# A gated convolution of a fused two-layer kernel: half-paired products, a ScalarE copy out of PSUM, and a contraction on two engines

**Profiler page.** The page is one execution under the profiler, slowest core; times in us unless marked ns, Lnnn a source line. Parts: engine busy times, 40 slices in busy tenths (PEclk is TensorE's granted clock), DMA queues, the critical chain, the costliest instruction groups (busy, mean ns, idle before and its releaser), DMA issues.

```text
span 862.9 us, 18972 instructions
## 1 busy us (share of the span) xinstructions
PE 723.1 (84%) x5819; PEld 453.8 (53%) x5820; DVE 589.6 (68%) x1224; ACT 404.2 (47%) x768; POOL 279.4 (32%) x265
## 2 busy tenths in 40 slices
PE   3188889989989579978999999999966999747775
PEld 2156656666666445545666666656533444424443
DVE  5489889888897685533333333326688999988996
ACT  3057667767778344424555655543312000025664
POOL 2724333333344007600000000025485577013331
PEclk9599999999999579989999999999987999858999
DMA  9633223222320004411111111134210010000001
GB/s 304 235 105 98 71 80 103 72 74 85 89 65 3 20 9 159 138 38 35 52 61 55 55 61 49 61 133 143 67 30 6 20 30 19 0 0 7 25 24 44
DMA packets 47152, 58.75 MB, mean 68 GB/s; under 512 B 6659, under 2 KB 40195, under 8 KB 46853
## 3 DMA queue, kind: packets, MB, share of 16 engines
q1 hardware_dynamic: 44036, 49.81, 18.7%
q0 software_dynamic: 3072, 8.39, 3.0%
HBM read 36.42 MB, written 16.52 MB: 61 GB/s over the span
## 4 chain that ended last, share of the span: by engine, by line
PE 57%; DVE 21%; issue 11%; ACT 5%; DVEq 2%; SPq 1%; DMA 1%; ACTq 0%; POOL 0%; POOLq 0%
PE ps L1618 9%; PE ps L1490 6%; PE ps L1491 6%; PE ps L1492 6%; PE ps L1547 5%; PE ps L1548 4%; PE ps L1549 4%; DVE smax L1024 3%; PE ps L1559 2%; PE ps L1403 2%; PE ps L1419 1%; DVE plo L1019 1%; PE ps L1421 1%; PE ps L1434 1%; PE ps L1435 1%
## 5 line engine op out<-in xcount | busy, mean ns | idle before, releaser
L1143 DVE SCALAR_TENSOR_TENSOR act<-ps,sil 128x512 f32<-128x512 f32 x71 | 49.0, 690 | 139.6 <-ACT sil L826 139.1
L665 POOL TENSOR_TENSOR plo<-probs,phi 128x512 f16<-128x512 f32 x64 | 77.3, 1208 | 141.1 <-ACT probs L802 139.2
L714 POOL DMA_INDIRECT xnorm<-y_rows,pos x32 | 30.4, 949 | 238.0 <-DMA y_rows<-ys 212.7
L799 ACT ACTIVATE phi<-ps 128x512 f16<-128x512 f32 x128 | 77.1, 603 | 46.1 <-PE ps L1435 44.8
L1024 DVE TENSOR_REDUCE smax<-ps 128x4 f32<-128x512 f32 x128 | 86.2, 680 | 14.6 <-PE ps L1421 14.3
L826 ACT ACTIVATE sil<-ps 128x512 f32<-128x512 f32 x71 | 42.4, 597 | 114.0 <-PE ps L1549 64.3
L1618 PE MATMUL ps<-kv,toep 128*128 128x512 f32 x192 | 84.6, 603 | 9.0 <-DVEq L411 8.3
L802 ACT ACTIVATE probs<-ps 128x512 f32<-128x512 f32 x128 | 76.7, 599 | 1.4 <-POOL plo L665 1.4
L1147 DVE TENSOR_TENSOR alo<-act,ahi 128x512 f16<-128x512 f32 x71 | 52.8, 744 | 30.5 <-ACT ahi L832 30.5
L832 ACT ACTIVATE ahi<-act 128x512 f16<-128x512 f32 x71 | 44.7, 629 | 52.5 <-DVE act L1143 52.5
L1419 PE MATMUL ps<-mqk,c 128*128 128x512 f16 x128 | 51.1, 399 | 21.4 <-issue 16.7
(11 more groups left out here) (241 smaller groups left out, 2027.4 us busy)
## 6 DMA issues: line engine op xcount, KB each, us to landing
wstage<-in_experts SPq DMA_DIRECT2D x32, 384.0 KB, 3.2
xs<-x_rows SPq DMA_DIRECT2D x39, 128.0 KB, 2.0
y_rows<-ys SPq DMA_DIRECT2D x39, 128.0 KB, 1.7
x_rows<-zeros SPq DMA_DIRECT2D x3, 1280.0 KB, 13.3
wstage<-in_experts SPq DMA_DIRECT2D x16, 192.0 KB, 2.4
ctxT<-in_ctxT SPq DMA_DIRECT2D x8, 256.0 KB, 2.5
qst<-qhi SPq DMA_DIRECT2D x16, 128.0 KB
kT<-in_ctxT SPq DMA_DIRECT2D x1, 2048.0 KB
```

Of the source, the lines that this page charges most:

```text
L665: pool.tensor_tensor(plo[:, tr % 4, :], probs[:, tr % 2, :], phi[:, tr % 4, :], ALU.subtract).then_inc(plo_ready[0], 1)
L799: a.activation(phi[:, tr % 4, :], ps[:, 2 + tr % 2, :], ACT.Exp, scale=SCALE)
```

**Timings so far.**

| what | value |
|---|---|
| median of 3 runs | 862.13 us (861.2 to 865.69) |
| the profiled execution's own time | 864.82 us |
| its span in the profile | 862.9 us |
| mean granted TensorE clock | 0.932 of full speed |
| TensorE busy (matmuls) | 723.1 us, 84% |
| VectorE busy | 589.6 us, 68% |
| ScalarE busy | 404.2 us, 47% |
| GpSimd busy | 279.4 us, 32% |
| last gather of the experts' stage issued | 631.6 us |
| first convolution matmul | 652.5 us |
| all heads but the first: start of the matmuls on the chain | 668.1 us |
| last sum of the convolution begins | 748.8 us |

**Reference program.**

```python
def _L1_xattn_ref(k, v, q, ssm_kernel, D, head_dim):
    ...
    kv = jnp.einsum('bhil,bhjl->bijhl', k_, v_)
    kv_f = jnp.fft.rfft(kv, n=fft_size)
    kernel_f = jnp.fft.rfft(ssm_kernel, n=fft_size)
    y = jnp.fft.irfft(kv_f * kernel_f, n=fft_size)[..., :L]
    out = y + kv * D[None, None, None, :, None]
    out = jnp.einsum('bijhl,bhil->bjhl', out, q_)
    ...
x = x + jnp.tanh(g_xattn[1]) * _L1_xattn_ref(ctx_2048, ctx_2048, _layernorm(x, axis=-1), L1_xattn_ssm_kernel, L1_xattn_D, 8)
```

**Modification.** A head's 64 products of channels i and j are symmetric. Now 48 of them are made and convolved: all j with the low four i, and the high four j with the high four i. ScalarE copies the convolved columns from PSUM to SBUF in three instructions a piece, the middle one transposed, and so restores 8 by 8. VectorE multiplies the first piece of a head by the query, GpSimd the second; VectorE sums both. Eight heads of `kv` and Toeplitz blocks are buffered for four; the first eight are made between the gathers, from the fifth tile on. The skip diagonal is made for each head, and the loops of the stage are unrolled.

```diff
@@ -45,7 +45,10 @@
 LCH = (NE - EARLY) * EW // (SHG * CH)
 YBUF = 4
 LH = 16
-KVBUF = 4
+KVBUF = 8
+YSB = 4
+HH = HD // 2
+PAIRED = HD * HH + HH * HH
 F2 = 512
 XS, WS, AS = 32.0, 256.0, 16.0
 BS = 128.0
...
 
         kT = conv("kT", [P, KC, B, S], F32)
-        qT = conv("qT", [P, KC, B, S], F32)
-        kv = [conv(f"kv{i}", [P, KC, B, HD, HD], F32) for i in range(KVBUF)]
+        kv = [conv(f"kv{i}", [P, KC, B, PAIRED], F32) for i in range(KVBUF)]
         toep = [conv(f"toep{i}", [P, D], F32) for i in range(KVBUF)]
         skip = conv("skip", [P, LH], F32)
-        diag = conv("diag", [P, LH, P], F32)
-        yq = [conv(f"yq{i}", [P, B * HD, HD], F32) for i in range(2)]
+        diag = conv("diag", [P, 2, P], F32)
+        ysb = [conv(f"ysb{i}", [P, B, HD, HD], F32) for i in range(YSB)]
         had = conv("had", [P, F2 // P, F2], F16)
         ffn_at = rest_at
         xq = ffn("xq", [P, B, D], F32)
         oT = ffn("oT", [P, KC, B, S], F32)
+        qT = ffn("qT", [P, KC, B, S], F32)
...
             for k in range(KVBUF):
                 load_kernel(k, k)
             meet(sp, experts_done)
 
-            with sp.Fori(0, LH // KVBUF - 1) as i:
-                for k in range(KVBUF):
-                    sp.wait_ge(y_full, KC * KVBUF * i + KC * (k + 1))
-                    load_kernel(KVBUF * i + (k + KVBUF), k)
+            for h in range(KVBUF, LH):
+                sp.wait_ge(y_full, KC * (h - KVBUF + 1))
+                load_kernel(h, h % KVBUF)
             meet(sp, conv_done)
 
 
...
+            def products(h):
+                k = h % KVBUF
+                if h >= KVBUF:
+                    pool.wait_ge(y_full, KC * (h - KVBUF + 1))
+                pool.wait_ge(toep_loaded[k], 16 * (h // KVBUF + 1))
+                k0 = toep[k][:, 0:P]
+                pool.tensor_scalar(diag[:, h % 2, :], ident, skip[:, h:h + 1], None, ALU.mult).then_inc(diag_ready, 1)
+                for c in range(KC):
+                    lo, hi = (kT[:, c, :, h * HD + i * HH:h * HD + (i + 1) * HH] for i in range(2))
+                    both = kT[:, c, :, h * HD:(h + 1) * HD]
+                    pool.tensor_tensor(kv[k][:, c, :, 0:HD * HH].rearrange("p b (j i) -> p b j i", j=HD), both.unsqueeze(3).to_broadcast([P, B, HD, HH]),
+                                       lo.unsqueeze(2).to_broadcast([P, B, HD, HH]), ALU.mult)
+                    pool.tensor_tensor(kv[k][:, c, :, HD * HH:].rearrange("p b (j i) -> p b j i", j=HH), hi.unsqueeze(3).to_broadcast([P, B, HH, HH]),
+                                                hi.unsqueeze(2).to_broadcast([P, B, HH, HH]), ALU.mult)
+                pool.wait_ge(diag_ready, h + 1)
+                pool.tensor_tensor(k0, k0, diag[:, h % 2, :], ALU.add).then_inc(kv_ready, 1)
+
             for b in range(B):
                 if b >= YBUF:
                     pool.wait_ge(combined, b - YBUF + 1)
                 for y, pos in ((y1, pos1), (y2, pos2)):
                     pool.indirect_dma_start(y[b % YBUF], None, y_rows, bass.IndirectOffsetOnAxis(ap=pos[:, b:b + 1], axis=0)).then_inc(gathered[b % YBUF], 16)
-
-
-            pool.wait_ge(kt_loaded, 32)
-            pool.tensor_tensor(diag[:], ident.unsqueeze(1).to_broadcast([P, LH, P]), skip[:].unsqueeze(2).to_broadcast([P, LH, P]), ALU.mult).then_inc(diag_ready, 1)
-            pool.wait_ge(diag_ready, 1)
-
-            def products(h, k, hr):
-                if hr >= KVBUF:
-                    alone(pool, y_full, KC * h - KC * (KVBUF - 1))
-                alone(pool, toep_loaded[k], h * (16 // KVBUF) + (16 - k * (16 // KVBUF)))
-                k0 = toep[k][:, 0:P]
-                pool.tensor_tensor(k0, k0, diag[:, bass.ds(h, 1), :].rearrange("p a l -> p (a l)"), ALU.add)
-                for c in range(KC):
-                    kc = kT[:, c, :, bass.ds(h * HD, HD)]
-                    kv_ins = pool.tensor_tensor(kv[k][:, c], kc.unsqueeze(3).to_broadcast([P, B, HD, HD]), kc.unsqueeze(2).to_broadcast([P, B, HD, HD]), ALU.mult)
-                kv_ins.then_inc(kv_ready, 1)
-
-            for k in range(KVBUF):
-                products(k, k, k)
-            with pool.Fori(0, LH // KVBUF - 1) as i:
-                for k in range(KVBUF):
-                    products(KVBUF * i + (k + KVBUF), k, KVBUF)
+                if b == YBUF:
+                    pool.wait_ge(kt_loaded, 32)
+                if 0 <= b - YBUF < KVBUF:
+                    products(b - YBUF)
+            pool.wait_ge(qt_ready, B)
+
+            for h in range(LH):
+                u = (KC * h + 1) % YSB
+                pool.wait_ge(y_copied, KC * h + 2)
+                pool.tensor_tensor(ysb[u][:], ysb[u][:], qT[:, 1, :, h * HD:(h + 1) * HD].unsqueeze(2).to_broadcast([P, B, HD, HD]), ALU.mult)\
+                    .then_inc(prods_ready, 1)
+                if h + KVBUF < LH:
+                    products(h + KVBUF)
             meet(pool, conv_done)
 
...
+
+            for n in range(KC * LH):
+                a.wait_ge(y_full, n + 1)
+                if n >= YSB:
+                    a.wait_ge(o_ready, n - YSB + 1)
+                y = ps[:, n % 4 * 2:n % 4 * 2 + 2, :].rearrange("p k (b x) -> p (k b) x", x=HD * HD)
+                dst = ysb[n % YSB]
+                a.activation(dst[:, :, :, 0:HH], y[:, :, 0:HD * HH].rearrange("p b (j i) -> p b j i", j=HD), ACT.Copy)
+                a.activation(dst[:, :, 0:HH, HH:], y[:, :, HH * HH:HD * HH].rearrange("p b (i j) -> p b j i", i=HH), ACT.Copy)
+                a.activation(dst[:, :, HH:, HH:], y[:, :, HD * HH:PAIRED].rearrange("p b (j i) -> p b j i", j=HH), ACT.Copy).then_inc(y_copied, 1)
             meet(a, conv_done)
...
-            with v.Fori(0, LH // 2) as i:
-                for par in range(2):
-                    head = bass.ds(i * (2 * HD) + par * HD, HD)
-                    for c in range(KC):
-                        alone(v, y_full, 4 * i + (2 * par + c + 1))
-                        prods = yq[c][:].rearrange("p (b j) i -> p b j i", b=B)
-                        v.tensor_tensor(prods, ps[:, 4 * par + 2 * c:4 * par + 2 * c + 2, :].rearrange("p k (b j i) -> p (k b) j i", j=HD, i=HD),
-                                        qT[:, c, :, head].unsqueeze(2).to_broadcast([P, B, HD, HD]), ALU.mult).then_inc(y_used, 1)
-                        alone(v, y_used, 4 * i + (2 * par + c + 1))
-                        v.tensor_reduce(oT[:, c, :, head], prods, AX.X, ALU.add).then_inc(o_ready, 1)
+
+            def contract(h, c):
+                v.tensor_reduce(oT[:, c, :, h * HD:(h + 1) * HD], ysb[(KC * h + c) % YSB][:], AX.X, ALU.add).then_inc(o_ready, 1)
+
+            for h in range(LH + 1):
+                if h < LH:
+                    u = KC * h % YSB
+                    v.wait_ge(y_copied, KC * h + 1)
+                    v.tensor_tensor(ysb[u][:], ysb[u][:], qT[:, 0, :, h * HD:(h + 1) * HD].unsqueeze(2).to_broadcast([P, B, HD, HD]), ALU.mult)\
+                        .then_inc(prods_chain, 1)
+                if h > 0:
+                    v.wait_ge(prods_ready, h)
+                    contract(h - 1, 1)
+                if h < LH:
+                    v.wait_ge(prods_chain, h + 1)
+                    contract(h, 0)
...
@@ -1606,19 +1633,21 @@
             meet(pe, experts_done)
 
 
-            def convolve(h, k, hr):
+            def convolve(h):
+                k = h % KVBUF
                 pe.wait_ge(kv_ready, h + 1)
                 for c in range(KC):
-                    if hr >= 2:
-                        alone(pe, y_used, KC * h + (c - 3))
+                    n = KC * h + c
+                    if n >= 4:
+                        pe.wait_ge(y_copied, n - 3)
                     for half in range(2):
-                        o = ps[:, 4 * (k % 2) + 2 * c + half, :]
+                        o = ps[:, n % 4 * 2 + half, :].rearrange("p (b x) -> p b x", b=B // 2)[:, :, 0:PAIRED]
                         for m in range(c + 1):
-                            cols_in = kv[k][:, m, half * (B // 2):(half + 1) * (B // 2)].rearrange("p b j i -> p (b j i)")
+                            cols_in = kv[k][:, m, half * (B // 2):(half + 1) * (B // 2), :]
                             mm = pe.matmul(o, toep[k][:, (c - m) * P:(c - m + 1) * P], cols_in, start=(m == 0), stop=(m == c))
                     mm.then_inc(y_full, 1)
 
-            convolve(0, 0, 0)
+            convolve(0)
             for b in range(B):
                 if b >= 2:
                     pe.wait_ge(qt_ready, b - 1)
...
-            for k in range(1, KVBUF):
-                convolve(k, k, k)
-            with pe.Fori(0, LH // KVBUF - 1) as i:
-                for k in range(KVBUF):
-                    convolve(KVBUF * i + (k + KVBUF), k, KVBUF)
+            for h in range(1, LH):
+                convolve(h)
             pe.wait_ge(o_ready, KC * LH)
```

(7 more changed lines are left out.)

**Outcome.** Slower: a run takes 1.1% more time than it did.

The changed kernel takes 871.66 us (median of 4 runs, 868.83 to 874.92) against 861.91 us before (4 runs, 861.2 to 865.69). The ratio is 1.0109, with a 95% interval of 1.0073 to 1.0144: about 1% slower, and 0.7 us from the predicted 871. The profiled execution took 874.13 us, with a span of 871.7 us and a mean granted TensorE clock of 0.930.

The account below looks back on a forecast made before the run. GpSimd was taken to bound the convolution's first eight heads and VectorE the last eight: 92 us against 80.6, 11 worse, less 2 won ahead, so about 9 us slower, 871 us; 8 times in 10 between 855 and 886.

Parts of the forecast that it names:

- TensorE held the convolution before, with 20 us to win: Convolution: TensorE is the bound at 5.3 us a head; at about 4.0, 16 heads could give back some 20 us.
- GpSimd becomes the bound of the first eight heads: Convolution, first eight turns: GpSimd's contraction product 1.9, later head's products 2.9, diagonal and addition 0.9, together 5.7 us.
- ScalarE's copies: Convolution: three copy instructions a piece, an estimated 1.5 us, so 3 us a head, off the path.
- VectorE's multiplication keeps GpSimd waiting: Convolution: VectorE's SBUF-only multiplication does not run beside GpSimd's passes; part of its 1.2 us adds to GpSimd's 5.7.
- 6.6 us a turn, then 4.5 us a head: Convolution: first eight heads 6.6 us each, 53 us; last eight, bound by VectorE with some stalls, 4.5 each, 36.
- Products between the gathers come late, but 2 us are won: Ahead of the convolution: 4 us products against 3.5 us tiles delay gathers; shorter tail and first convolution net 2 us won.
- The sum: Whole kernel: convolution 11 us worse, 2 us won ahead of it, net about 9 us slower, 871 us.

**Why the prediction came out, step by step.**

The prediction was 871 us and slower; the time is 871.66 us. The main cause of the loss is the work that the change gave to GpSimd. In the convolution GpSimd now sets the pace of the first eight heads, one turn (a multiplication by the query and the products of a later head) to a head: from the resumed matmuls to the last sum 88.4 us pass, for 80.7 before. With the products that it makes there for the last eight heads left out, that stretch took 63.5 us. The same engine is behind the second loss, of about the same size: products between the gathers brought the first convolution matmul 8.2 us later, and with them behind the gathers it came 12.2 us sooner again. The first loss was forecast, the second was forecast as a gain of 2 us. Several terms of the sum were off, in both directions, so the closeness of the total is partly luck.

**TensorE held the convolution before, with 20 us to win.** The price was right, the gain was not. With 384 columns TensorE needs 3.9 us a head for 5.2, as forecast (4.0). But the prediction counted 16 heads for TensorE in a stage where it had 15 left, since the first head is convolved ahead of it. These took 77.5 of the stage's 80.7 us. VectorE had all 16 heads there, at 2.54 us a piece (a multiplication of 1.22 us, a sum of 1.22, a short wait), 78.8 us from its first sum to its last. It held the stage as much as TensorE did. With the symmetric products alone, contracted by VectorE from PSUM, the stage took 79.4 us: the smaller convolution is worth 1.3 us there, not 20, until VectorE is relieved. Two engines within 5% of each other have to be priced together.

**GpSimd becomes the bound of the first eight heads.** Right, and the cause of the convolution's 7.7 us. In each of eight turns of 7.42 us GpSimd does its multiplication (2.3 us), the diagonal and its addition (1.0) and four products (3.2), 6.5 us in all, and waits about 1 us for VectorE. The eight turns take 60.4 us, where eight heads at TensorE's new pace would take 31. With the products of the last eight heads left out, the kernel took 850.07 us for 871.66. ScalarE's copies (about 1.15 us a piece) are off the path, as forecast.

**VectorE's multiplication keeps GpSimd waiting.** Right, priced at 0.9 us a head and measured at 0.98: with that multiplication reading PSUM in place of a second SBUF tile, and ScalarE copying the second pieces only, the turn was 6.44 for 7.42 us and the kernel took 865.2 us. The Trainium skill, "SBUF — State Buffer", section "Who interferes with whom", says that a VectorE instruction with at most one SBUF input, outside the two-port modes, doesn't contend with GpSimd, and that one with two does when GpSimd reads SBUF. By that rule, the trace agrees: 0.57 us for the fourth product with one SBUF input on VectorE's side, 1.55 with two.

**6.6 us a turn, then 4.5 us a head.** This step missed, twice. The turn was 7.42 us: GpSimd's multiplication costs 2.34 us, and had been priced at the products' 1.91. Its four products took 3.2 us for 2.9. The likely reason for the first, which no run isolated, is that the products broadcast both inputs from small tiles, while the multiplication reads one input in full. In the last eight heads VectorE took 3.39 us each, because VectorE's three passes left almost no gap, while waits and stalls of 0.9 us had been added. That pace is below TensorE's 3.9 us a head, and it lasted only because of work done ahead: when VectorE began with the eleventh head, TensorE had four heads left, and it then ran without a pause, 17.2 us. The eight turns took 60.4 us for 53, the rest up to the last sum 25.8 for 36. So the first error cost 7 us and the second gave back 10, and 11.4 us worse was forecast for the stage where 7.7 was measured.

The Trainium skill, "GPSIMD Engine Reference", section 3.1, has an elementwise addition of two inputs at 4,497 ns on GpSimd against 2,293 on VectorE, for 2,048 float32: 1.96 times. Here it is 2.34 against 1.22 us for 1,024, 1.9 times: it agrees. An estimate from that figure, half of 4,497, would have been 2.2 us for the multiplication, nearer than the 1.91 that the sum used.

**Products between the gathers come late, but 2 us are won.** The mechanism was named and the sign was wrong. The prediction set 4 us of products against a tile's 3.5 us. They take 4.8, and GpSimd also issues two gathers, so it needs 7.1 us a tile, for eight tiles. It went from waiting 19.5 us for gather buffers to waiting 0.4. VectorE was blocked too, 4.30 us in a pass of 0.69 us. The two limits lie close together: when GpSimd paused between its products, 16 such passes of VectorE fell from 29.4 to 15.0 us in all, and the experts' stage still ended no earlier, since VectorE then waited 11.0 us for gathers. With the products behind all gathers the first convolution matmul came 12.2 us earlier, yet the kernel took 880.13 us: the norm that the query needs was blocked instead, and the query came 32.2 us behind that matmul, for 14.5. Up to the first convolution matmul the change cost 8.2 us against before; the shorter first convolution gave 1.1 back.

**The sum.** Forecast: 11 lost in the convolution, 2 won ahead. Measured from the first gather: 7.7 lost in the convolution, 7.1 lost ahead (8.2 less 1.1), 0.9 won behind, 13.9 in all. The timed medians differ by 9.7 us only. The unchanged part in front of the first gather varied by 6 us between the eight profiles, so the missing 4 us may be chance in four runs or a real, smaller effect on that part; no run here tells which.

**What to carry to other kernels.**

Work moved off the busiest engine must be priced on the engine that gets it with everything that engine does in the same turn: GpSimd had gathers plus products in one stage (7.1 us a tile) and multiplication plus products in the next (7.42 us a head). Before crediting a smaller matmul, add up the next engine's whole stage; here VectorE's pieces already filled 78.8 of its 80.7 us. Beside a busy GpSimd, let VectorE read one operand from PSUM where it can: that alone gave back 8.5 us in the convolution.

**What the hardware showed that was not expected.**

A VectorE pass with two SBUF inputs can wait for more than one GpSimd pass. With products of 1.03 and 0.60 us in a row, a step on 16 columns that takes 0.17 us alone took 4.03, 4.07 and 4.10 us, and a pass of 0.69 us took up to 4.30: it ended only behind the fourth product. The Trainium skill, "SBUF — State Buffer", section "Summary: rules for kernel authors", says that the engine that issues second is blocked until the first one's instruction is done; here the measured wait covers four instructions, and the measurement decides. In the convolution the same kind of pass waited for one product only (1.94 for 1.22 us), and with a semaphore wait between products the longest was 1.79 us. What decides between one and four passes stays open: it was not the place of the diagonal pass, since with that behind the products 4.21 us were still seen. Beside the same products a step on 16 columns with only one SBUF input stood 3.61 us, for 0.19 us in the kernel before, so one SBUF input alone didn't always keep VectorE clear of GpSimd.
